# Attention softmax: the first five heads' exponential reads the score bank on ScalarE, with the negated maximum as its bias

## The chip, the cores and the metric

The kernel runs on one NeuronCore of a Trainium2 chip. The engines are PE (TensorE), DVE (VectorE), ACT (ScalarE), POOL (GpSimd) and SP (which issues DMAs). They run at the same time and meet at semaphores. The metric is the time on the device in microseconds (us), the median of several runs; lower is better.

## What is computed

A transformer of four layers (L0 to L3) works on x of two batches with 512 rows each and 128 features. Each layer has a cross attention with 16 heads over a context of 77 keys, and then a feed-forward part: two layers with fp8 products (L0, L2) and two mixtures of eight experts (L1, L3). The attention of layer 3, cut to what matters (the other layers differ in scale, biases and mask):

```python
Q = (feat1_query @ Wq.T).reshape(B, Nq, H, Dh).transpose(0, 2, 1, 3)
K = (feat2_key_value @ Wk.T).reshape(B, Nkv, H, Dh).transpose(0, 2, 1, 3)
V = (feat2_key_value @ Wv.T).reshape(B, Nkv, H, Dh).transpose(0, 2, 1, 3)
dots = jnp.einsum('bhqd,bhkd->bhqk', Q, K) / jnp.sqrt(jnp.float32(Dh))
dots = jnp.where(mask[:, None, None, :] == 0, jnp.float32(-1000000000.0), dots)
attn = jax.nn.softmax(dots, axis=-1)
out = jnp.einsum('bhqk,bhkd->bhqd', attn, V)
```

## The kernel before

A tile is 128 rows of x; there are eight in each layer and 32 in all, called tile 0 (first of L0) to tile 31 (last of L3) here. Two tiles make a unit: tiles 0 and 1, 2 and 3, and so on. Attention work on one tile k goes through these items:

- S. PE computes the scores of the 16 heads, 16 x 77 = 1232 columns, in three parts c = 0, 1, 2 of 5, 5 and 6 heads (`HEADS`, L1236, and in L1 and L3 the mask at L1238). Each part fills one of four PSUM banks, `SC`, taken in turn. Part c of tile k + 1 needs the bank of four parts before: its part 1 goes where part 0 of tile k was. DVE then reduces each part to a maximum for each head (L954), waits for its last reduction, and subtracts the maximum from each part, bank to `probs` in SBUF (L960, `scores_taken` after each). Here PE's wait at L1233 for a free bank is answered.
- X. ACT takes the exponential of `probs` in place, in two instructions of 770 and 462 columns (`HALVES`, L691): the first waits until two parts are subtracted, the second for the third.
- N. DVE sums each head's exponentials (L970, two instructions, one after each exponential), takes reciprocals (`rden`, L974), and POOL multiplies `probs` by them (L572).
- T. PE transposes `probs` in ten pieces (L1252) into the banks `TB`; ACT copies them to SBUF (`PT`, L702, L705).
- PV, once for each unit, PE: 20 matmuls with the values (L1265). ACT moves the result out (L714, in L1 L712), PE transposes it back (L1273), DVE adds it to x (L839, "back"). Then come normalisation (L816, L819, L822, POOL L567, L829), transposes (L1202), ACT copies (`xnT`, `xb`: L674, L676, L678), the feed-forward part (L1285 and ACT L720 or L724 in L0 and L2; L1294 and a router on DVE in L1 and L3), and the queries of the next layer (L1208, ACT L683 or L685).

All engines go through one list, `ORDER`, written by `_order`. In it S(k + 1) of PE comes before T(k). X has two places. For the second tile of a unit (odd k, "the tile that X runs ahead of") the list has X(k), PV, T(k - 1): on ACT the exponential comes first. For the first tile of a unit (even k) it has T(k - 1), the copies `xnT` and `Vp` (L660), and X(k) only then: on ACT the exponential stands behind them. Tile 0 has X early, and tile 17 has it behind copies. DVE has S(k), then what is due of normalisation, then N(k). `probs`, `mx`, `den` and `rden` have three buffers each.

Of the kernel before, what the change touches and what calls it, by code (L numbers as in the profile page):

```python
# [21 lines left out]
U = 4  # L22
# [5 lines left out]
NL = 4  # L28
HEADS = [(0, 5), (5, 10), (10, 16)]
HALVES = [(0, SK * HEADS[1][1]), (SK * HEADS[1][1], HK)]  # L30
CH = [(c, min(P, HK - c)) for c in range(0, HK, P)]
# [263 lines left out]
def build(nc, x_in, kv_in, sqw_in, col_in, row_in, w1_in, w2_in, w3_in, wo3_in, b13_in, mask3_in, k8_in,  # L295
          fb2_in, esel_in, out):
    with ExitStack() as ctx:
# [138 lines left out]
        scores_taken = sem("scores_taken")  # L436
        exp_ready = sem("exp_ready")
        rden_ready = sem("rden_ready")
        probs_ready = sem("probs_ready")
# [46 lines left out]
        def bank(item, c):  # L486
            return SC[(3 * (nth("S", *item) - 1) + c) % 4]

        def bank_of(key):
# [128 lines left out]
        def _(act):  # L618
# [15 lines left out]
            for item in ORDER:  # L634
# [52 lines left out]
                elif kind == "X":  # L687
                    k = nth(*item) - 1
                    for c, (k0, k1) in enumerate(HALVES):
                        act.wait_ge(scores_taken, 3 * k + 2 + c)  # L690
                        act.activation(probs[:, k % 3, k0:k1], probs[:, k % 3, k0:k1],  # L691
                                       ACT.Exp).then_inc(exp_ready, 1)
                elif kind == "T":
# [100 lines left out]
        def _(dve):  # L794
# [58 lines left out]
            for item in ORDER:  # L853
# [95 lines left out]
                elif kind == "S":  # L949
                    k = nth(*item) - 1  # L950
                    r = k % 3
                    for c, (h0, h1) in enumerate(HEADS):
                        dve.wait_ge(scores_full, 3 * k + c + 1)
                        ins = dve.tensor_reduce(mx[:, r, h0:h1], bank(item[1:], c)[:, 0:SK * (h1 - h0)]  # L954
                                                .rearrange("p (h k) -> p h k", k=SK), AX.X, ALU.max)
                    link(ins)
                    if k >= 3:
                        dve.wait_ge(pt_full, 3 * (k - 2))
                    for c, (h0, h1) in enumerate(HEADS):
                        dve.tensor_tensor(  # L960
                            probs[:, r, SK * h0:SK * h1].rearrange("p (h k) -> p h k", k=SK),
                            bank(item[1:], c)[:, 0:SK * (h1 - h0)].rearrange("p (h k) -> p h k", k=SK),
                            mx[:, r, h0:h1].rearrange("p (h a) -> p h a", a=1).broadcast_to([P, h1 - h0, SK]),
                            ALU.subtract).then_inc(scores_taken, 1)
                elif kind == "N":
                    k = nth(*item) - 1
                    r = k % 3
                    for c, (k0, k1) in enumerate(HALVES):
                        dve.wait_ge(exp_ready, 2 * k + 1 + c)
                        ins = dve.tensor_reduce(den[:, r, k0 // SK:k1 // SK],  # L970
                                                probs[:, r, k0:k1].rearrange("p (h k) -> p h k", k=SK),
                                                AX.X, ALU.add)
# [186 lines left out]
        def _(pe):  # L1159
            pe.wait_ge(ld_ident, 16)  # L1160
            pe.wait_ge(ld_kv, 16)
            for item in ORDER:
# [53 lines left out]
                elif kind == "S":  # L1216
# [13 lines left out]
                    for c, (h0, h1) in enumerate(HEADS):  # L1230
                        n = 3 * k + c
                        if n >= 4:
                            pe.wait_ge(scores_taken, n - 3)  # L1233
                        dst = bank(item[1:], c)[:, 0:SK * (h1 - h0)]
# [85 lines left out]
                elif kind == "moe1":  # L1320
# [19 lines left out]
                    if e0 == 0:  # L1340
                        if b == 0:
                            pe.wait_ge(ld_w1, 32)
                            pe.wait_ge(ld_small, 64)

                            pe.wait_ge(scores_taken, 3 * nth("S", 1, U - 1, UT - 1))
                            pe.wait_ge(pt_copied, 3 * nth("T", 1, U - 1, UT - 1))
                        pe.wait_ge(x_split, b + 1)
                        up(FT * E * b)
# [24 lines left out]
                elif kind == "moe3":  # L1373
                    _, b, e0, e1 = item
                    if b == 0 and e0 == 0:
                        pe.wait_ge(w3_split, 4)
                        pe.wait_ge(scores_taken, 3 * nth("S", 3, U - 1, UT - 1))

# [121 lines left out]
```

## Time and profile before

| | us |
|---|---|
| median of 3 runs | 608.83 |
| lowest and highest | 608.53, 611.72 |
| span of the profiled execution | 606.5 |

The page of the profile gives for each engine its busy time and its share of the span, then the chain of work that ended last, as shares by engine and by line. The attention of L0 and L1 lies between 26 and 185 us, the experts of L1 between 190 and 364 us, the attention of L2 and L3 between 366 and 534 us, and the experts of L3 behind it. The timeline lists instructions of an engine in order of start; "x3" is a run of three equal ones, with the time from the start of the first to the end of the last.

### The profile page before, as it was taken

The page shows a single profiled execution, that of the slowest core. Times are in us where ns is not written, and L with a number is a line of the kernel's source. Part 1 is how long each engine was busy: PE and PEld are TensorE (multiplying, and loading weights), DVE is VectorE, ACT ScalarE, POOL GpSimd, SP SyncE. Part 2 cuts the span into 40 slices and gives each one's busy share as a digit, 9 for nine tenths or more (in the row PEclk, how much of TensorE's full clock was granted, in tenths as well). Part 3 has the DMA queues.
Part 4 walks back from the last instruction along what each step waited for, and adds up shares of the span by engine and source line. Part 5 has one row for each costly group of instructions (what it writes and reads, how often), then busy time and mean ns, then how long its engine had stood idle before and what let it go on. Part 6 is the DMA issues. An engine that isn't in the chain of part 4 may idle for free.

```text
span 606.5 us, 6310 instructions
## 1 busy us (share of the span) xinstructions
PE 495.2 (82%) x2060; PEld 341.3 (56%) x2060; DVE 406.2 (67%) x939; ACT 230.8 (38%) x449; POOL 199.7 (33%) x133
## 2 busy tenths in 40 slices
PE   4867678789888999899898995885686678999894
PEld 3545455557666666555564662564554446677572
DVE  3989988977775454362555338787988976743454
ACT  3341554435534343364342432443442345302102
POOL 3215633353432325224242224552143334400001
PEclk9986999979997999899997998997987979899998
DMA  8900000000000000000003000000000000000000
GB/s 324 400 4 0 1 1 1 0 1 1 2 0 1 0 2 0 0 1 18 1 1 138 1 0 1 1 0 2 1 1 0 0 1 1 1 0 1 0 2 35
DMA packets 3055, 14.27 MB, mean 24 GB/s; under 512 B 720, under 2 KB 1104, under 8 KB 2640
## 3 DMA queue, kind: packets, MB, share of 16 engines
q1 hardware_dynamic: 2016, 12.97, 5.4%
q10 hardware_dynamic: 1008, 0.91, 0.5%
q8 instruction: 17, 0.28, 0.2%
q14 instruction: 14, 0.11, 0.1%
HBM read 13.35 MB, written 0.52 MB: 23 GB/s over the span
## 4 chain that ended last, share of the span: by engine, by line
PE 53%; DVE 27%; ACT 10%; issue 6%; POOL 2%; DMA 1%; POOLq 0%; SPq 0%; DVEq 0%; ACTq 0%
PE TB L1362 9%; PE SC L1236 7%; PE MB L1265 5%; DVE mx L954 4%; PE SC L1337 4%; PE SC L1336 4%; PE SC L1335 4%; DVE probs L960 4%; ACT probs L691 3%; PE TB L1252 3%; PE SC L1399 2%; PE SC L1401 2%; PE SC L1400 2%; ACT PT L702 2%; DVE PT L1100 2%
## 5 line engine op out<-in xcount | busy, mean ns | idle before, releaser
L572 POOL TENSOR_TENSOR probs<-probs,rden 128x1232 f32<-128x1232 f32 x32 | 72.3, 2258 | 163.1 <-DVE rden L974 163.1
L1100 DVE SCALAR_TENSOR_TENSOR PT<-SC,col,PT 128x512 f32<-128x512 f32 x64 | 48.0, 749 | 80.7 <-ACT PT L748 61.6
L1236 PE MATMUL SC<-Kp,xnT 128*128 128x385 f32 (+1 forms) x192 | 92.8, 595 | 6.3 <-ACT xnT L685 2.9
L1252 PE MATMUL TB<-sqw,probs 128*128 128x128 f32 x320 | 50.6, 293 | 47.5 <-ACT PT L702 34.8
L691 ACT ACTIVATE probs<-probs 128x770 f32<-128x770 f32 x64 | 42.2, 710 | 99.7 <-DVE probs L960 99.7
L1362 PE MATMUL TB<-PT,w 128*128 128x512 f32 x128 | 69.0, 621 | 10.6 <-DVE PT L1100 10.6
L1265 PE MATMUL MB<-PT,Vp 128*128 128x256 f32 (+1 forms) x320 | 74.8, 391 | 0.0
L1335 PE MATMUL SC<-x_part,w_hi 128*128 128x512 f32 x128 | 73.8, 576 | 0.0
L1252 PEld LDWEIGHTS TB<-sqw,probs 128*128 128x128 f32 x320 | 37.2, 145 | 64.1 <-ACT PT L702 42.4
L748 ACT ACTIVATE PT<-SC,col 128x512 f32<-128x512 f32 x64 | 43.9, 687 | 74.8 <-PE SC L1337 74.8
L1265 PEld LDWEIGHTS MB<-PT,Vp 128*128 128x128 f32 (+1 forms) x320 | 63.4, 199 | 14.4 <-issue 6.0
L702 ACT ACTIVATE PT<-TB 128x512 f32<-128x512 f32 (+1 forms) x96 | 43.5, 488 | 61.0 <-PE TB L1252 59.9
L567 POOL TENSOR_TENSOR rstd<-ve,mhalf 128x2 f32<-128x2 f32 (+1 forms) x40 | 29.3, 734 | 111.1 <-DVE ve L822 108.2
L954 DVE TENSOR_REDUCE mx<-SC 128x5 f32<-128x385 f32 (+1 forms) x96 | 52.4, 578 | 13.5 <-PE SC L1238 9.1
L1236 PEld LDWEIGHTS SC<-Kp,xnT 128*128 128x128 f32 x192 | 39.0, 223 | 30.1 <-issue 11.8
L970 DVE TENSOR_REDUCE den<-probs 128x10 f32<-128x770 f32 x64 | 47.8, 788 | 12.0 <-ACT probs L691 11.9
L1337 PE MATMUL SC<-x_part,w_lo 128*128 128x512 f32 x128 | 51.3, 401 | 0.0
L1336 PE MATMUL SC<-x_part,w_hi 128*128 128x512 f32 x128 | 51.3, 401 | 0.0
L960 DVE TENSOR_TENSOR probs<-SC,mx 128x385 f32<-128x385 f32 (+1 forms) x96 | 50.2, 579 | 1.1
L599 POOL TENSOR_TENSOR PT<-PT 128x512 f32<-128x512 f32 x14 | 18.0, 1282 | 92.8 <-DVE PT L1089 79.5
L556 POOL TENSOR_TENSOR w_lo<-w,w_hi 128x1024 fp32r<-128x1024 f32 x16 | 38.0, 2377 | 18.8 <-ACT w_hi L632 18.8
L1131 DVE SCALAR_TENSOR_TENSOR w_hi<-MB,w_lo 128x512 fp32r<-128x512 f32 x32 | 20.4, 685 | 24.9 <-PE MB L1382 24.9
(186 smaller groups left out, 768.1 us busy)
## 6 DMA issues: line engine op xcount, KB each, us to landing
w<-w_in SPq DMA_DIRECT2D x1, 4096.0 KB, 15.1
kv<-kv_in SPq DMA_DIRECT2D x4, 512.0 KB, 8.1
w<-w_in SPq DMA_DIRECT2D x1, 2048.0 KB, 19.6
kv<-w_in SPq DMA_DIRECT2D x1, 2048.0 KB, 7.6
sqw<-sqw_in SPq DMA_DIRECT2D x1, 808.0 KB, 12.4
x<-x_in SPq DMA_DIRECT2D x1, 512.0 KB, 3.8
out<-x SPq DMA_DIRECT2D x2, 256.0 KB, 2.0
row<-row_in ACTq DMA_DIRECT2D x1, 378.5 KB, 6.8
```

Source lines behind the costliest of these rows:

```text
L572: pool.tensor_tensor(pv, pv, rden[:, k % 3, :].rearrange("p (h a) -> p h a", a=1) .broadcast_to([P, H, SK]), ALU.mult).then_inc(probs_read ...
L691: act.activation(probs[:, k % 3, k0:k1], probs[:, k % 3, k0:k1], ACT.Exp).then_inc(exp_ready, 1)
L954: ins = dve.tensor_reduce(mx[:, r, h0:h1], bank(item[1:], c)[:, 0:SK * (h1 - h0)] .rearrange("p (h k) -> p h k", k=SK), AX.X, ALU.max)
L960: dve.tensor_tensor(probs[:, r, SK * h0:SK * h1].rearrange("p (h k) -> p h k", k=SK), bank(item[1:], c)[:, 0:SK * (h1 - h0)].rearrange("p ...
L1100: dve.scalar_tensor_tensor(out=gg[:, j % 2, :], in0=SC[2 * (j % 2)][:, :], scalar=col[:, bass.ds(e * 2 * FT + (COL["b1"][0] + j), 1)], in1 ...
L1236: ins = pe.matmul(dst, q, Kp[l % 2][:, u * B // U, SK * h0:SK * h1], start=True, stop=not masked)
L1252: ins = pe.transpose(TB[n % 2][0:m, P * (c - c0):P * (c - c0) + P], probs[:, k % 3, k0:k0 + m], ident)
L1265: ins = pe.matmul(ps[:, 0:UQ], Vp[0:m, l % 2, u * B // U, c, :], PT[0:m, half, c, :], start=(c == 0), stop=(c == len(CH) - 1))
L1335: pe.matmul(dst, hi, x_hi[b], start=True, stop=False)
L1336: pe.matmul(dst, hi, x_lo[b], start=False, stop=False)
L1337: ins = pe.matmul(dst, lo, x_hi[b], start=False, stop=True)
L1362: pe.matmul(TB[m % 2][:, :], w2[:, e, j, :], gg[:, n % 2, :], start=(j == 0), stop=(j == FT - 1)).then_inc(y_step, 1)
```

## The change

The part c = 0 (`BIASED` = 1 part, five heads) no longer goes through DVE's subtraction. DVE's maximum of this part is stored negated and announced at once (`max_ready`). ACT takes five exponentials of 77 columns, one for each head because the bias is one number per row, straight from the score bank to `probs`, with the negated maximum as bias, and announces `scores_read` after the fifth. The exponential of 770 columns becomes one of 385. PE's wait for the bank of part 0 is now on `scores_read` (`taken`). DVE's first reduction of a tile additionally waits that `mx` of three tiles before was read, and ACT waits that `probs` of three tiles before was transposed.

```diff
+        def taken(pe, n):
+
+            k, c = divmod(n, 3)
+            if c < BIASED:
+                pe.wait_ge(scores_read, BIASED * k + c + 1)
+            else:
+                pe.wait_ge(scores_taken, (3 - BIASED) * k + c - BIASED + 1)
...
                 elif kind == "X":
                     k = nth(*item) - 1
+                    r = k % 3
+                    if k >= 3:
+                        act.wait_ge(pt_full, 3 * (k - 2))
+                    for c in range(BIASED):
+                        act.wait_ge(max_ready, BIASED * k + c + 1)
+                        for h in range(*HEADS[c]):
+                            at = SK * (h - HEADS[c][0])
+                            ins = act.activation(probs[:, r, SK * h:SK * h + SK], bank(item[1:], c)[:, at:at + SK],
+                                                 ACT.Exp, bias=mx[:, r, h:h + 1])
+                        ins.then_inc(scores_read, 1)
                     for c, (k0, k1) in enumerate(HALVES):
-                        act.wait_ge(scores_taken, 3 * k + 2 + c)
-                        act.activation(probs[:, k % 3, k0:k1], probs[:, k % 3, k0:k1],
-                                       ACT.Exp).then_inc(exp_ready, 1)
+                        k0 = max(k0, SK * HEADS[BIASED][0])
+                        if k0 < k1:
+                            act.wait_ge(scores_taken, (3 - BIASED) * k + 2 + c - BIASED)
+                            act.activation(probs[:, r, k0:k1], probs[:, r, k0:k1], ACT.Exp).then_inc(exp_ready, 1)
...
                     for c, (h0, h1) in enumerate(HEADS):
                         dve.wait_ge(scores_full, 3 * k + c + 1)
+                        if c == 0 and k >= 3:
+                            dve.wait_ge(scores_read, BIASED * (k - 2))
                         ins = dve.tensor_reduce(mx[:, r, h0:h1], bank(item[1:], c)[:, 0:SK * (h1 - h0)]
-                                                .rearrange("p (h k) -> p h k", k=SK), AX.X, ALU.max)
+                                                .rearrange("p (h k) -> p h k", k=SK), AX.X, ALU.max,
+                                                negate=c < BIASED)
+                        if c < BIASED:
+                            ins.then_inc(max_ready, 1)
                     link(ins)
                     if k >= 3:
                         dve.wait_ge(pt_full, 3 * (k - 2))
-                    for c, (h0, h1) in enumerate(HEADS):
+                    for c, (h0, h1) in list(enumerate(HEADS))[BIASED:]:
...
                         if n >= 4:
-                            pe.wait_ge(scores_taken, n - 3)
+                            taken(pe, n - 4)
```

The two waits of PE ahead of the experts (L1345, L1377) become three calls of `taken`, for the three parts of the last tile.

## Rows read from the trace of the kernel before

**Rows 1.** The page: busy time of each engine, and the chain by engine.
```profile
PE 495.2 (82%) x2060; PEld 341.3 (56%) x2060; DVE 406.2 (67%) x939; ACT 230.8 (38%) x449; POOL 199.7 (33%) x133
...
PE 53%; DVE 27%; ACT 10%; issue 6%; POOL 2%; DMA 1%; POOLq 0%; SPq 0%; DVEq 0%; ACTq 0%
```

**Rows 2.** Groups by shape: line, operation, count | busy us, mean ns | idle before, releaser.
```profile
L748 ACT ACTIVATE PT<-SC,col 128x512 f32<-128x512 f32 x64 | 43.9, 687 | 74.8 <-PE SC L1337 74.8
L691 ACT ACTIVATE probs<-probs 128x770 f32<-128x770 f32 x32 | 27.0, 843 | 99.7 <-DVE probs L960 99.7
L691 ACT ACTIVATE probs<-probs 128x462 f32<-128x462 f32 x32 | 18.4, 576 | 0.0
L714 ACT ACTIVATE oT<-MB,col 128x256 f32<-128x256 f32 x12 | 5.5, 459 | 6.4 <-PE MB L1265 6.4
```

**Rows 3.** The same view, DVE's maximum and subtraction of five heads.
```profile
L954 DVE TENSOR_REDUCE mx<-SC 128x5 f32<-128x385 f32 x64 | 33.5, 550 | 8.8 <-PE SC L1238 5.4 <-PE SC L1236 2.8
L960 DVE TENSOR_TENSOR probs<-SC,mx 128x385 f32<-128x385 f32 x64 | 32.8, 554 | 1.1
```

**Rows 4.** Timeline around tile 5: start us, us, instruction [idle before <-releaser].
```profile
78.17 1.55 DVE L954 TENSOR_REDUCE mx<-SC 128x5 f32<-128x385 f32 x3
79.76 1.57 DVE L960 TENSOR_TENSOR probs<-SC,mx 128x385 f32<-128x385 f32 x3
80.82 1.32 ACT L691 ACTIVATE probs<-probs 128x770 f32<-128x770 f32 x2 [7.54 <-DVE probs L960]
...
82.05 0.46 ACT L714 ACTIVATE oT<-MB,col 128x256 f32<-128x256 f32 x1
82.40 1.39 ACT L702 ACTIVATE PT<-TB 128x512 f32<-128x512 f32 x3
...
83.96 0.28 ACT L663 ACTIVATE Vp<-MB 128x128 f32<-128x128 f32 x1
84.13 0.26 ACT L665 ACTIVATE Vp<-MB 80x128 f32<-80x128 f32 x1
```

**Rows 5.** Timeline around tile 2: its first sum waits for the exponential.
```profile
54.60 1.50 DVE L970 TENSOR_REDUCE den<-probs 128x10 f32<-128x770 f32 x2 [0.37 <-ACT probs L691]
```

**Rows 6.** Timeline around tile 4, exponential, sums and next copy.
```profile
70.60 1.33 ACT L691 ACTIVATE probs<-probs 128x770 f32<-128x770 f32 x2
...
71.48 1.49 DVE L970 TENSOR_REDUCE den<-probs 128x10 f32<-128x770 f32 x2
...
72.06 0.38 ACT L674 ACTIVATE xb<-MB 128x256 fp8e4<-128x256 f32 x1
```

**Rows 7.** Timeline: X(12), and part 1 of S(13), second row.
```profile
148.38 1.31 ACT L691 ACTIVATE probs<-probs 128x770 f32<-128x770 f32 x2
...
148.66 0.81 PE L1236 MATMUL SC<-Kp,xnT 128*128 128x385 f32 x2
```

**Rows 8.** Timeline: S(19), X(18), T(18) and ACT's L714.
```profile
388.04 2.24 PE L1236 MATMUL SC<-Kp,xnT 128*128 128x385 f32 x6
...
388.74 1.31 ACT L691 ACTIVATE probs<-probs 128x770 f32<-128x770 f32 x2
...
394.44 1.04 PE L1252 MATMUL TB<-sqw,probs 128*128 128x128 f32 x8
...
395.13 0.45 ACT L714 ACTIVATE oT<-MB,col 128x256 f32<-128x256 f32 x1
```

**Rows 9.** Timeline, ACT ahead of tile 15: a table load, and L712 behind X(15).
```profile
171.88 1.28 ACT L691 ACT_TABLE_LOAD   x1
...
175.22 0.36 ACT L712 ACTIVATE oT<-MB 128x256 f32<-128x256 f32 x1
```

**Rows 10.** Timeline around tile 24: exponential and sums.
```profile
448.98 1.31 ACT L691 ACTIVATE probs<-probs 128x770 f32<-128x770 f32 x2
...
450.26 1.49 DVE L970 TENSOR_REDUCE den<-probs 128x10 f32<-128x770 f32 x2
```

More of the change, by code:

```diff
@@ L29 @@
 HEADS = [(0, 5), (5, 10), (10, 16)]
+BIASED = 1
 HALVES = [(0, SK * HEADS[1][1]), (SK * HEADS[1][1], HK)]
@@ L437, in build @@
         exp_ready = sem("exp_ready")
+        max_ready = sem("max_ready")
+        scores_read = sem("scores_read")
         rden_ready = sem("rden_ready")
@@ L968, in _ @@
                     for c, (k0, k1) in enumerate(HALVES):
-                        dve.wait_ge(exp_ready, 2 * k + 1 + c)
+                        if BIASED < 2:
+                            dve.wait_ge(exp_ready, 2 * k + 1 + c)
+                        elif c == 0:
+                            dve.wait_ge(scores_read, BIASED * (k + 1))
+                        else:
+                            dve.wait_ge(exp_ready, k + 1)
                         ins = dve.tensor_reduce(den[:, r, k0 // SK:k1 // SK],
@@ L1343, in _ @@
                             pe.wait_ge(ld_small, 64)
-                            pe.wait_ge(scores_taken, 3 * nth("S", 1, U - 1, UT - 1))
+                            for c in range(3):
+                                taken(pe, 3 * (nth("S", 1, U - 1, UT - 1) - 1) + c)
                             pe.wait_ge(pt_copied, 3 * nth("T", 1, U - 1, UT - 1))
@@ L1376, in _ @@
                         pe.wait_ge(w3_split, 4)
-                        pe.wait_ge(scores_taken, 3 * nth("S", 3, U - 1, UT - 1))
+                        for c in range(3):
+                            taken(pe, 3 * (nth("S", 3, U - 1, UT - 1) - 1) + c)
                     def share(e):
```

## The prediction

> **What bounds the kernel now.** I read the page first: PE is busy for 82% of the span, DVE for 67%, ACT for 38%, and the chain that ended last runs through all three in turn, 53%, 27% and 10% [rows 1]. So no engine's sum decides, and 32 tiles have to be followed one by one. Nothing of the experts' parts changes; what counts is the attention of L0 to L3. Second I read the chain in order of time there, and third the timeline around each tile, for two things: which engine waits ahead of X, and what comes next behind X on ACT.
>
> Two kinds of tile come out. At 17 early tiles (the odd ones but 1 and 17, and 0, 2 and 16) ACT stands idle until DVE has subtracted: ahead of X(5) for 7.54 us [rows 4]. DVE's maxima, two subtractions, ACT's two exponentials, and then L714, L702 and PE's transposes are one chain. At the other 15, the late tiles, X starts when ACT comes round to it, after the copies of T(k - 1), and DVE has long subtracted; the sums then start at the end of the first exponential (70.60 + 0.84 against 71.48) [rows 2, 6]. ACT is not busy, but it is in the way there.
>
> **The price of five small exponentials.** No row shows an exponential of 77 columns with a bias from SBUF. The nearest: L714, an ACTIVATE with a bias per row from PSUM, 256 columns, 0.459 us, and L748, the same with Gelu and 512 columns, 0.687 us [rows 2]. The slope of ACT is about 0.85 ns a column: (843 - 576) / 308 = 0.87 by the exponentials, (687 - 459) / 256 = 0.89 by these two [rows 2]. Taking 179 columns off L714 at 0.82 to 0.89 leaves 0.30 to 0.31 us. Instructions follow each other sooner than they last: L702 starts 0.35 us after L714, L663's successor 0.17 us after it (82.05 to 82.40, 83.96 to 84.13) [rows 4], about 0.10 us less than their duration. That gives 0.20 to 0.22 us apart; I take 0.22, so five take 1.10 us, and the last ends 0.10 later. Lower end: the 0.17 of L663, which has no bias and 128 columns, less 51 columns, 0.13 us. Upper end: no overlap at all, 0.32 us.
>
> The Trainium skill, page "ScalarE: Activation LUTs", section "What ACT_TABLE_LOAD costs", prices such an instruction with a bias operand at 280 ns + 0.833 ns a column, and lets neighbours overlap by 93 ns: for 77 columns 0.25 us apart. By that price the sum below would be an estimated 2 us higher, 610.2 us. For L714's 256 columns the page's price is 0.49 us, where the row has 0.459, so it errs to the dear side here.
>
> **What goes and comes at each tile.** Let s be the start of the first subtraction.
> Removed on DVE: one subtraction of 385 columns. Two starts are some 0.48 us apart (1.57 us for three, less two, of which the last is the larger and ends it; X starts 1.06 us after s, behind two) [rows 4]. So DVE is done 0.48 us sooner, 32 times 0.48 = 15 us of its 406 [rows 1, 3].
> Halved on ACT: 770 columns to 385. The two exponentials took 1.23 us until ACT's next start (80.82 to 82.05) [rows 4], 0.75 and 0.48; 385 columns cost 0.42, so the pair costs 0.90. With the five: 2.00 us in place of 1.23.
>
> Early tile (ACT idle). The first maximum ends at s - 1.05, 0.55 us [rows 3] after the start of three, and the five exponentials are issued by s + 0.1, under the other two maxima: hidden. Their cover would be gone if ACT were busy until then. The exponential of 385 columns starts at s + 0.58, behind one subtraction; the last at s + 1.12, behind the second; ACT's next start is s + 1.60. Before it was s + 2.29 (79.76 to 82.05) [rows 4]: 0.69 us gained. Where the sums waited for the exponential, as at tile 2 [rows 5], they start at s + 1.12 and not s + 1.94: 0.82 gained. What is late next there is the two subtractions themselves.
>
> Late tile (ACT behind its copies). X starts at the same time t. ACT's next copy starts at t + 2.00, not t + 1.23: 0.77 lost. The sums start at t + 1.64 (1.10 + 0.51 + 0.03), not t + 0.87: 0.77 lost where they waited for ACT. Behind them are rden, POOL's multiplication and DVE's normalisation. DVE's gain of 0.48 counts only where nothing on ACT's path is later.
>
> The added waits: DVE's on `mx` of three tiles before and ACT's on `probs` of three tiles before are long answered. PE's wait for the bank of part 0 is the real one. At a late tile DVE freed it early; now it is held until t + 1.23, and behind PE's wait stand the rest of S(k + 1), PV and T(k). At tile 12, part 1 of S(13) started at 148.66, and X(12) at 148.38 [rows 7]: the bank is free at 149.61, 0.95 us of stall. At tile 18, S(19) started at 388.04, its second part 0.65 later at 388.69, X(18) at 388.74 [rows 8]: free at 389.97, 1.28 us of stall. L714 behind it started at 395.13, and could have at 394.44 + 0.20 [rows 8], so 0.79 of it arrives. At the 12 other late tiles that matter, part 1 came after t + 1.23.
>
> **The sum along the chain**, tile by tile (+ is lost):
> L0: tile 0, -0.69. Tile 2, -0.82 (the chain goes by DVE's sums) [rows 5]. Tile 3, -0.69. Tiles 4 and 6, +0.77 each [rows 6]. Tiles 5 and 7, -0.69 each. Tile 1 is covered: POOL and DVE come later.
> L1: tile 8, -0.45: its sums wait for DVE's keys, and DVE is 0.48 sooner. Tile 9, -0.69. Tile 10, +0.77. Tile 12, +0.95. Tile 14, +0.77. Tiles 11 and 13 gain nothing, PE's 20 matmuls of PV end later than X. Tile 15 gains 0.04 only: ACT loads a table from 171.88 for 1.28 us [rows 9], which takes the cover from the five exponentials; with +0.77 from tile 14 they start at 173.95, and L712 at 175.95 in place of 175.22 [rows 9], +0.73 for both tiles.
> L2: tile 16, -0.48 (DVE). Tile 17, +0.77. Tile 18, +0.79. Tiles 20 and 22, +0.77 each. Tiles 21 and 23, -0.69 each. Tile 19 is in 18's term.
> L3: tiles 24 and 26, +0.36 each: the sums started at 450.26 behind DVE, now at 448.98 + 1.64 = 450.62 [rows 10]. Tiles 25 and 27, -0.69 each. Tile 28, -0.48: PE and DVE decide. Tile 29 none. Tile 30, +0.54: its copy L678 waited 0.2 for PE, so 0.77 less that. Tile 31, -0.48.
>
> Gains: 0.69 x 9 = 6.21 (tiles 0, 3, 5, 7, 9, 21, 23, 25, 27), 0.82, 0.45, 0.48 x 3 = 1.44, 0.04: 8.96. Losses: 0.77 x 7 = 5.39 (4, 6, 10, 14, 17, 20, 22), 0.95, 0.79, 0.36 x 2 = 0.72, 0.54: 8.39. Net -0.57 us. Against the profiled execution that is a span of 605.9 for 606.5; the median of 608.83 stands 2.3 above that span, which start and end cost in both kernels. Forecast: 608.83 - 0.57, some 608.2 us.
>
> The small exponentials' distance enters at 13 places (the seven at 0.77, and tiles 12, 15, 18, 24, 26, 30) five times each, so 10 ns more are 0.65 us more. Its lower end, 0.13, gives 608.2 - 5.9 = 602.3; its upper, 0.32, gives 614.7.
>
> **The rivals.**
> First, faster: ACT's longer block at late tiles is covered. For it: ACT is busy for 38% only [rows 1]. Against it: rows 6, where sums and copies stand right behind X. If half of the losses, 4.2 us, were covered, or the exponentials came every 0.15 us (-4.6), the time would be 604.
> Second, slower: the bank of part 0 is held by ACT's queue, and PE stalls. It decides wherever part 1 of S(k + 1) comes before t + 1.23. I have priced two places; the margin is only 0.2 to 0.4 us at tiles 20 and 28. Whatever lengthens the five lengthens the hold and ACT's block alike: at 0.32 us apart it is 5 x 0.10 x 13 = 6.5, or 614.7, and half of that together with a stall at tiles 20 and 28 gives 611.5 to 612. The skill's 0.25 us, named above, lies on the way to it.
> Third, the change does not do what it says: the five exponentials don't run under the maxima, but behind them, ACT being late by the signal. Then each of the nine gains of 0.69 falls to 0.48 at most, +1.9 us, and the time is 610.1.
> DVE as a new bound is none: it loses work.
>
> **How the numbers follow.** Forecast and third rival, both inside 0.5% of the time: 0.62. First rival 0.20, second 0.18. A half percent is 3.04 us, about what a measurement of this kernel can tell from no change: faster is below 605.8, slower above 611.9. Range: 603.8 to 612.3, which leaves out the outer parts of both ends of the exponentials' price.
>
> **What would show it.** Right: L691 has five short instructions a tile, 0.32 us each and 0.22 apart; at tile 5 L714 starts 1.60 us behind the first subtraction; at tile 4 the next copy starts 2.00 behind X; S(13) and S(19) show a wait of PE for ACT of about 1 us; DVE's busy time is 18 us lower (32 subtractions of 0.554), ACT's higher by 32 x (5 x 0.32 - 0.33) = 41. Wrong: the exponentials cost under 0.15 or over 0.27; PE waits for L691 at more tiles; DVE's instructions that run long beside POOL's fall otherwise, at 2 us each; or PE's granted clock moves over the attention.

## The result, and the profile after

| | before, us | after, us |
|---|---|---|
| median of 15 runs each, taken in turns | 609.49 | 605.73 |
| lowest and highest | 606.20, 612.36 | 604.46, 608.53 |
| span of the profiled execution | 606.5 | 606.6 |

The ratio is 0.9942, with an interval of 0.9923 to 0.9961: 3.5 us less, between 2.4 and 4.7. The profiled execution of after was one of its longest (608.47 us). A second profile of the same kernel, taken in E4, has a span of 603.1, 3.4 under that of before. Of the 3.5 us between the two, 2.1 lie ahead of the first scores (28.92 for 26.78), where PE's first matmul waits longer for the DMA of `kv`, until 9.94 us for 8.42 (7.67 in the profile of before). Where a stretch is compared below, it is that second profile; what happens at one tile is the same in both.

The page of the kernel after, the lines of [rows 1]:

```profile
PE 496.7 (82%) x2060; PEld 340.7 (56%) x2060; DVE 391.3 (64%) x907; ACT 258.5 (43%) x609; POOL 199.6 (33%) x133
...
PE 56%; DVE 24%; ACT 12%; issue 6%; DMA 1%; POOL 1%; POOLq 0%; SPq 0%; DVEq 0%; ACTq 0%
```

DVE lost 14.9 us of its 406.2 and ACT gained 27.7. The prediction had 18 and 41. Both counts were full durations, and the page counts the time in which neighbours overlap once.

Groups by shape of the kernel after, ACT's and DVE's instructions on `probs`, against [rows 2, 3]:

```profile
L707 ACT ACTIVATE probs<-SC,mx 128x77 f32<-128x77 f32 x160 | 37.9, 332 | 65.4 <-DVE mx L978 65.3
L987 DVE TENSOR_TENSOR probs<-SC,mx 128x385 f32<-128x385 f32 x32 | 17.9, 559 | 1.1
L714 ACT ACTIVATE probs<-probs 128x385 f32<-128x385 f32 x32 | 17.2, 539 | 5.4 <-DVE probs L987 5.4
```

The small exponential lasts 332 ns, dearer than the 0.30 to 0.31 us extrapolated from [rows 2]. The distance between two, which is what the sum uses, comes out the other way, and the late tile shows it.

Timeline of the kernel after around tile 5, an early one, against [rows 4] (start, duration, instruction, idle before and its releaser):

```profile
79.86 1.56 DVE L978 TENSOR_REDUCE mx<-SC 128x5 f32<-128x385 f32 x3
80.50 1.19 ACT L707 ACTIVATE probs<-SC,mx 128x77 f32<-128x77 f32 x5 [5.53 <-DVE mx L978]
81.46 1.10 DVE L987 TENSOR_TENSOR probs<-SC,mx 128x385 f32<-128x385 f32 x2
82.05 1.14 ACT L714 ACTIVATE probs<-probs 128x385 f32<-128x385 f32 x2 [0.35 <-DVE probs L987]
83.09 0.46 ACT L736 ACTIVATE oT<-MB,col 128x256 f32<-128x256 f32 x1
```

The five start 0.64 us after the first maximum and are over before the first subtraction has ended; ACT idles 0.35 us behind them. ACT's next work starts 83.09 - 81.46 = 1.63 us behind the first subtraction, where 1.60 was predicted and 2.29 stood before.

The same view around tile 4, a late one, against [rows 6]:

```profile
71.69 1.18 ACT L707 ACTIVATE probs<-SC,mx 128x77 f32<-128x77 f32 x5
...
72.73 1.03 ACT L714 ACTIVATE probs<-probs 128x385 f32<-128x385 f32 x2
73.32 1.50 DVE L1002 TENSOR_REDUCE den<-probs 128x10 f32<-128x770 f32 x2 [1.36 <-ACT probs L714]
73.62 0.41 ACT L685 ACTIVATE xb<-MB 128x256 fp8e4<-128x256 f32 x1
```

Five take 72.73 - 71.69 = 1.04 us, 0.208 each, against the 1.10 that I took. The sums start 1.63 us behind X (1.64 predicted, 0.88 before), so 0.75 is lost on their way. The next copy is 1.93 us behind X (2.00 predicted). Before it was 1.46 behind and not 1.23 (70.60 to 72.06 in [rows 6]), because it waited for PE there. So on the copy's way this tile loses 0.47 and not 0.77; at tile 6, where the copy followed X by 1.22 (89.75 to 90.97), it loses 0.71. The Trainium skill, page "ScalarE: Activation LUTs", section "What ACT_TABLE_LOAD costs", gives by its rule 0.344 us for the duration and 0.25 for the distance. The duration agrees within 4% (332 ns), but two neighbours here overlap by 0.12 us, not 0.093, so its 610.2 us was too dear.

The two stalls at the bank of part 0, PE's scores of S(13) with X(12), then S(19) with X(18), against [rows 7, 8]:

```profile
147.35 0.81 PE L1268 MATMUL SC<-Kp,xnT 128*128 128x385 f32 x2
...
147.88 1.17 ACT L707 ACTIVATE probs<-SC,mx 128x77 f32<-128x77 f32 x5
...
149.11 0.91 PE L1268 MATMUL SC<-Kp,xnT 128*128 128x385 f32 x2 [0.78 <-ACT probs L707]
...
388.69 0.81 PE L1268 MATMUL SC<-Kp,xnT 128*128 128x385 f32 x2
...
389.38 1.19 ACT L707 ACTIVATE probs<-SC,mx 128x77 f32<-128x77 f32 x5
...
390.62 1.69 PE L1268 MATMUL SC<-Kp,xnT 128*128 128x385 f32 x4 [1.12 <-ACT probs L707]
```

Both are where they were expected. The second part of S(13) would have followed the first by 0.81 us (147.35 to 148.16) and starts at 149.11, 0.95 later; that of S(19) would have started at 388.69 + 0.65 = 389.34 and starts at 390.62, 1.28 later. These are the two numbers predicted, and so is the hold: PE starts 149.11 - 147.88 = 1.23 and 390.62 - 389.38 = 1.24 us behind X (1.23), X being at 147.88 and 389.38. The five are 0.06 shorter than assumed, the signal to PE as much longer. Over the whole kernel the list of waits has PE behind ACT's small exponentials only five times:

```profile
ACT probs L707 <- DVE mx L978: 65.3, 15, 8.1
...
PE SC L1268 <- ACT probs L707: 5.3, 5, 2.0
```

The other three waits were not priced. The longest, 2.01 us at S(3), stands where PE waited 2.27 us for DVE before; those at S(2) and S(17) are 0.65 and 0.70 us.

So the steps looked at here have their priced size, but for the copy at tile 4, and yet the sum, -0.57 us, is not what the runs say. The distance of 0.208 accounts for some of it: 13 places x 5 x 0.012 = 0.78 us, so -1.35. The other 2 us had to be looked for elsewhere.

### The profile page after: what moved, and what is told of

Its sections match the earlier page's. It is cut to its first block, busy times and chain, and to the rows that moved or that the text cites. A ratio compares the mean times of both kernels' runs of the same rounds, so it can differ in the third digit from the quotient of the medians.

```text
span 606.6 us, 6498 instructions
## 1 busy us (share of the span) xinstructions
PE 496.7 (82%) x2060; PEld 340.7 (56%) x2060; DVE 391.3 (64%) x907; ACT 258.5 (43%) x609; POOL 199.6 (33%) x133
## 4 chain that ended last, share of the span: by engine, by line
PE 56%; DVE 24%; ACT 12%; issue 6%; DMA 1%; POOL 1%; POOLq 0%; SPq 0%; DVEq 0%; ACTq 0%
PE SC L1268 9%; PE TB L1395 9%; PE MB L1297 6%; PE SC L1369 4%; PE SC L1367 4%; PE SC L1368 4%; PE TB L1284 4%; DVE mx L978 3%; ACT PT L724 3%; ACT probs L714 2%; DVE den L1002 2%; PE SC L1433 2%; PE SC L1435 2%; ACT probs L707 2%; PE SC L1434 2%
## 5 line engine op out<-in xcount | busy, mean ns | idle before, releaser
L1268 PE MATMUL SC<-Kp,xnT 128*128 128x385 f32 (+1 forms) x192 | 96.7, 615 | 9.8 <-ACT probs L707 5.3
L1395 PE MATMUL TB<-PT,w 128*128 128x512 f32 x128 | 67.7, 611 | 10.7 <-DVE PT L1132 10.7
L1367 PE MATMUL SC<-x_part,w_hi 128*128 128x512 f32 x128 | 72.4, 566 | 0.0
L707 ACT ACTIVATE probs<-SC,mx 128x77 f32<-128x77 f32 x160 | 37.9, 332 | 65.4 <-DVE mx L978 65.3
L1268 PEld LDWEIGHTS SC<-Kp,xnT 128*128 128x128 f32 x192 | 39.7, 228 | 36.2 <-issue 13.7
L1368 PE MATMUL SC<-x_part,w_hi 128*128 128x512 f32 x128 | 50.7, 396 | 0.0
L714 ACT ACTIVATE probs<-probs 128x385 f32<-128x385 f32 x64 | 34.2, 570 | 5.7 <-DVE probs L987 5.4
```

Source lines behind the costliest of these rows:

```text
L707: ins = act.activation(probs[:, r, SK * h:SK * h + SK], bank(item[1:], c)[:, at:at + SK], ACT.Exp, bias=mx[:, r, h:h + 1])
L1268: ins = pe.matmul(dst, q, Kp[l % 2][:, u * B // U, SK * h0:SK * h1], start=True, stop=not masked)
L1367: pe.matmul(dst, hi, x_hi[b], start=True, stop=False)
L1368: pe.matmul(dst, hi, x_lo[b], start=False, stop=False)
L1395: pe.matmul(TB[m % 2][:, :], w2[:, e, j, :], gg[:, n % 2, :], start=(j == 0), stop=(j == FT - 1)).then_inc(y_step, 1)
```

## The experiments

All ratios are to the kernel before, with their interval. The figures in brackets are the lowest and highest run.

### E1 to E4: the parts of the change apart

E1 lets only the 17 early tiles use the new path, E2 only the 15 late ones. The constant `BIASED` becomes a function of the tile; the counts of the semaphores follow it.

```diff
-BIASED = 1
+EARLY = (0, 2, 3, 5, 7, 9, 11, 13, 15, 16, 19, 21, 23, 25, 27, 29, 31)
+def parts(k):
+    return 1 if k in EARLY else 0      # E1
+    return 0 if k in EARLY else 1      # E2
...
-                    for c in range(BIASED):
-                        act.wait_ge(max_ready, BIASED * k + c + 1)
+                    for c in range(parts(k)):
+                        act.wait_ge(max_ready, reads(k) + c + 1)
```

> ACT reads the score bank only at the 17 early tiles (0, 2, 3, 5, 7, 9, 11, 13, 15, 16, 19, 21, 23, 25, 27, 29, 31); the 15 late tiles have DVE's three subtractions and the two long exponentials as before. Theory of the prediction (gains of 0.69 at early tiles, losses at late tiles): the gains that stand at early tiles remain (0.69 x 9, 0.82, 0.48 twice, 0.04, and 0.69 more at tile 15, whose table load is met sooner), the losses go: 8.0 to 8.7 us faster than before, ratio 0.986 to 0.987. Rival (late tiles are covered, the gain of the change comes from both kinds): about the same as the changed kernel, ratio 0.993 to 0.995. Rival (the measured gain of 3.5 us is TensorE's clock falling otherwise): anything, without relation to the next run.

> ACT reads the score bank only at the 15 late tiles. Theory of the prediction: losses of about 0.70 us (with 0.21 us for one small exponential, as the trace of the changed kernel has it) at seven tiles, 0.9 and 0.7 at tiles 12 and 18, 0.3 at 24 and 26, less 0.45 at tiles 8 and 28: 5.5 to 7 us slower than before, ratio 1.009 to 1.012. Rival (late tiles are covered by other work): ratio 0.998 to 1.003. Together with the run of the early tiles alone it should add up to the change, ratio 0.994.

Measured: E1 596.21 us (595.13, 597.37), ratio 0.9775, 0.975 to 0.9801: 13.7 us less. E2 619.7 (618.51, 621.04), ratio 1.0166, 1.0138 to 1.0193: 10.1 more. Both signs are as expected and both sizes are larger. Together they give -3.6 us, the result of the whole change (-3.5). So the change is a sum of two opposite parts, and both are larger than priced: each lies outside the range that was expected of it. Of the prediction's terms, 9 x 0.69 + 0.82 + 2 x 0.48 + 0.04 = 8.03 us belong to E1's tiles, and 13.7 came, 1.7 times as much. E2's tiles have the losses, less what DVE gives at tiles 8 and 28: 8.39 - 0.45 - 0.48 = 7.46, or 6.7 at the measured distance, and 10.1 came, 1.5 times as much. The first rival, that late blocks are covered, falls with E2.

E3 takes all five heads in one exponential, with the first head's maximum as the bias of all five. It computes another softmax, but only ACT's block changes.

```diff
-                        for h in range(*HEADS[c]):
-                            at = SK * (h - HEADS[c][0])
-                            ins = act.activation(probs[:, r, SK * h:SK * h + SK], bank(item[1:], c)[:, at:at + SK],
-                                                 ACT.Exp, bias=mx[:, r, h:h + 1])
+                        h0, h1 = HEADS[c]
+                        ins = act.activation(probs[:, r, SK * h0:SK * h1], bank(item[1:], c)[:, 0:SK * (h1 - h0)],
+                                             ACT.Exp, bias=mx[:, r, h0:h0 + 1])
```

> The changed kernel with one exponential of 385 columns for part 0, under the bias of the first head of the part, in place of five with a bias each: four heads of each part 0 are taken under the wrong maximum, so what this shows is the price of splitting alone. The block of the part on ACT is then 0.45 us and not 1.04 us. Theory of the prediction (13 places at late tiles where the block's length is on the path): 13 x 0.6 = 7.7 us faster than the changed kernel, ratio to before 0.981 to 0.983. Rival (late blocks are covered): within 2 us of the changed kernel, ratio 0.990 to 0.994.

Timeline of E3 around tile 4, ACT:

```profile
70.55 0.58 ACT L706 ACTIVATE probs<-SC,mx 128x385 f32<-128x385 f32 x1
...
71.02 1.01 ACT L713 ACTIVATE probs<-probs 128x385 f32<-128x385 f32 x2
...
71.91 0.39 ACT L685 ACTIVATE xb<-MB 128x256 fp8e4<-128x256 f32 x1
```

Measured: 599.69 us (597.34, 601.13), ratio 0.9842, 0.9815 to 0.9868. Part 0 now holds ACT for 0.47 us in place of 1.04, and 13 places x 0.57 = 7.4 us were to be won over the whole change; 6.2 were. So ACT's block at late tiles is on the path for most of its length, and the loss is the price of five instructions where one would do.

E4 is the kernel after once more, without any edit, to see how far one profile of it can be trusted.

> The changed kernel once more, for a second profiled execution. Ratio 0.993 to 0.996. If TensorE's clock in the profiled executions is what moves single runs by 2 us and more, the stretches of the attention differ between this profile and the first one by 1 to 2 us at places where six matmuls of a tile's scores take 4.5 us in one and 2.3 us in the other, while the distances between X, the sums and the next copy on ACT are equal to 0.05 us.

Measured: 605.94 us (604.41, 606.42), ratio 0.9934, 0.991 to 0.9958. The time repeats; the span of the profile doesn't (603.1 for 606.6). The difference lies in stretches whose instructions are equal: 2.1 us of it ahead of the first scores, as said, the rest behind them. In the first profile S(18) lasted 4.47 us for six matmuls, in the second it did not, and before it was 2.3. Durations of PE's matmuls come at two sizes, so I looked at the clock.

The granted clock of PE over S(10) to S(12), a stretch in which the priced edits cost 0.77 us (tile 10): before, E4, and E1 (stretch, us, busy of PE, PEld, DVE, ACT, POOL with counts, granted clock, share of the DMA engines, GB/s):

```profile
121.92:142.82 20.90, 18.55 (x85) 12.88 (x85) 16.87 (x38) 8.09 (x19) 11.65 (x7) 0.85 0.00 1
```

```profile
119.21:139.53 20.32, 17.21 (x86) 12.31 (x85) 16.85 (x37) 10.01 (x31) 12.36 (x7) 0.92 0.00 1
```

```profile
117.88:136.08 18.20, 15.58 (x87) 11.53 (x85) 16.83 (x38) 9.07 (x26) 10.98 (x7) 1.00 0.00 1
```

PE's work is the same, and takes 18.55, 17.21 and 15.58 us. 1.00 is the upper level, 2.4 GHz; 0.85 is a mean of it and the lower one, 1.2 GHz. After gets this stretch 0.58 us shorter although 0.77 was lost in it; E1, where no priced gain lies in it, gets it 2.70 us shorter. That is beyond the scatter: with the code of before, this stretch takes 19.81 to 20.91 us in five profiles, and 18.20 or 18.21 in the four that have the new path at L1's early tiles and not at tile 10 (E1, E6, E8, E12).

Stretches of the profiles, us, from the start of the scores of one tile to those of another (T: start of the transposes); "priced" is what the prediction's terms give for after. The last column is the scatter: the same stretch in the profiles of those of E5, E6, E7, E9 and E11 (below) in which its code is that of before, but for ACT's added wait.

| | before | E4 (after) | E4 less before | priced | E1 | other profiles, code of before |
|---|---|---|---|---|---|---|
| start to S(0) | 26.38 | 26.78 | +0.40 | 0 | 26.38 | 26.30 to 26.77 |
| S(0) to S(4) | 39.13 | 37.18 | -1.95 | -2.20 | 37.42 | 39.10 to 41.51 |
| S(4) to S(10) | 56.41 | 55.25 | -1.16 | -0.98 | 54.08 | 56.85 to 57.09 |
| S(10) to S(12) | 20.90 | 20.32 | -0.58 | +0.77 | 18.20 | 19.81 to 20.91 |
| S(12) to T(15) | 36.89 | 39.97 | +3.08 | | 36.92 | 36.90 to 39.72 |
| T(15) to S(16), experts | 186.09 | 182.92 | -3.17 | | 186.06 | 181.69 to 186.38 |
| the last two together | 222.98 | 222.89 | -0.09 | +1.68 | 222.98 | 220.93 to 223.28 |
| S(16) to S(24) | 77.17 | 78.20 | +1.03 | +1.24 | 76.09 | 77.38 to 79.71 |
| S(24) to T(31) | 85.38 | 84.39 | -0.99 | -1.08 | 80.03 | 82.81 to 85.25 |
| T(31) to end, experts | 78.12 | 78.11 | -0.01 | 0 | 80.38 | 78.09 to 79.82 |

Four of the six stretches that the sum touches agree within 0.25 us (the experts of L1 and what lies ahead of them counted as one). In the other two E4 is 1.35 and 1.77 us shorter than the terms say. But a stretch scatters by as much as 2.5 us without any edit (the experts alone by 4.7), and in both of these two E4 lies inside the scatter. So the agreement is in part luck, and the two profiles can't say in which stretch the missing 2 us were won. The experts of L1, whose code is untouched, show what goes with such scatter. Two windows of them, before and E4:

```profile
250.00:262.00 12.00, 11.28 (x34) 7.25 (x35) 5.14 (x9) 5.98 (x9) 3.61 (x2) 0.86 0.00 0
```

```profile
250.00:262.00 12.00, 11.62 (x42) 7.49 (x41) 4.99 (x8) 7.64 (x10) 5.78 (x4) 1.00 0.00 1
```

The two don't cover exactly the same work, but the clock can be compared: part of the time at the lower level before, none in E4. The new theory: the edits move the length of PE's idle times by tenths of a microsecond, these decide which stretches run at the lower level, and so both gains and losses arrive enlarged, in places far from the edit. It is a theory at this point; the scatter between profiles of equal code fits it as well as the edits do.

### E5 to E7, E11: one layer at a time

If the gain were the priced one, early tiles of one layer alone would bring its own terms. E5 has the new path in the early tiles of L0, E6 in those of L1, E7 in L3, E11 in L2, everything else as in E1.

```diff
-    return 1 if k in EARLY else 0
+    return 1 if k in EARLY and k < 8 else 0          # E5
+    return 1 if k in EARLY and 8 <= k < 16 else 0    # E6
+    return 1 if k in EARLY and k >= 24 else 0        # E7
+    return 1 if k in EARLY and 16 <= k < 24 else 0   # E11
```

> ACT reads the score bank only at L0's early tiles 0, 2, 3, 5 and 7; all others as before. By the prediction's prices the chain gains 0.69 x 4 + 0.82 = 3.6 us, of which tile 0 gave only 0.3 in the run of all early tiles: 3.2 us, ratio 0.994 to 0.996. Theory now (TensorE's granted clock adds to a gain where PE restarts at its half level between attention items, mostly in L1 and L3): here little is added, since of L0's scores only S(5) ran at the half level before: 2.5 to 4.5 us faster. Rival (all gains are 1.6 times what was priced, whatever the layer): 5 us or more, ratio under 0.992.

> Only L1's early tiles 9, 11, 13 and 15 biased. By the prediction's prices 0.69 us is gained (tile 9 alone; at 11 and 13 PE's values end later than X). Theory of the clock: in the profile of the kernel before, S(10), S(11) take 3.9 and 4.3 us where 2.6 is full speed; in the run of all early tiles both take 2.6, so 2 to 4 us are gained, ratio 0.993 to 0.997. Rival (prices as predicted): ratio 0.998 to 1.000.

> Only L3's early tiles 25, 27, 29 and 31 biased. By the prediction's prices 0.69 + 0.69 + 0 + 0.48 = 1.9 us gained, ratio 0.997. Theory of the clock: S(24), S(26), S(28), S(31) took 3.9 to 5.1 us where 2.6 is full speed; each that starts at full speed adds 1.3 to 1.8 us, so 3 to 6 us gained, ratio 0.990 to 0.995. The profile should then have fewer slow ones of these than four.

> Only L2's early tiles 16, 19, 21 and 23 biased. By the prices, 0.48 + 0.69 + 0.69 with nothing at 19 where PE's values end later: 1.9 us faster, ratio 0.997. If the four layers' own runs add up to the run of all early tiles (13.8 us, of which L0, L1 and L3 alone gave 2.7, 3.2 and 0.2), this one gives 7.7, ratio 0.987. Theory of the clock (a gain in one stretch moves where the half level falls in the next ones, so the parts don't add up): 1 to 4 us, ratio 0.993 to 0.998.

| | us | ratio | interval | less than before, us |
|---|---|---|---|---|
| E5, L0 | 606.01 | 0.9955 | 0.9928 to 0.9981 | 2.7 |
| E6, L1 | 605.95 | 0.9947 | 0.9919 to 0.9974 | 3.2 |
| E11, L2 | 607.54 | 0.9957 | 0.9933 to 0.9981 | 2.6 |
| E7, L3 | 609.35 | 0.9997 | 0.9963 to 1.0032 | 0.2 |

E5, E6 and E11 came out in the range that the theory of the clock gave, but in E5 and E11 the priced gain (3.2 and 1.9 us) lies inside the interval too, so they don't decide. E6 does: 0.69 us were priced for L1's early tiles (tile 9), and 3.2 came (1.6 to 4.9). Its S(10) to S(12) is E1's, to the hundredth:

```profile
124.03:142.23 18.20, 15.58 (x86) 11.53 (x85) 16.84 (x38) 9.08 (x26) 10.97 (x7) 1.00 0.00 1
```

E6 also shows the clock at work in one kernel: its runs at a mean granted clock of 0.936 and 0.937 took 602.24 to 603.73 us, those at 0.925 to 0.930 took 607.59 to 609.08.

E7 missed what the theory of the clock expected, a ratio of 0.990 to 0.995; the priced 0.997 lies inside its interval. In its profile S(24) to T(31) is 82.25 us for 85.38, more than priced. The experts behind it, from T(31) to the end, before and E7:

```profile
528.35:606.47 78.12, 66.63 (x288) 48.45 (x288) 35.42 (x92) 10.79 (x19) 3.47 (x4) 0.97 0.02 7
```

```profile
525.60:605.92 80.32, 69.06 (x288) 50.38 (x288) 35.36 (x91) 10.83 (x19) 3.48 (x4) 0.92 0.02 7
```

The same 288 matmuls are busy for 69.06 in place of 66.63 us at a clock of 0.92 instead of 0.97, and 2.2 of the 3.1 us are gone. E7's edit is not needed for this: E11, whose code from S(24) on is that of before, has 82.81 and 79.82 us for the two stretches. Of the eleven profiles without the fill of E9, E10 and E12, five have S(24) to T(31) under 83 us (E1, E3, E7, E8, E11), and each of them has a last stretch of 79.7 to 80.6; of the six with 84 us or more, five have 78.1, and E2 (87.83) has 79.82. So a short stretch here and a lower clock in the next mostly come together; why is not shown.

The four parts sum to 8.7 us, near the 8.0 that were priced for all of these tiles, where all of them together bring 13.7. They don't add up: the gap is 5.0 us, with an interval of some 4 us either way. E11, which was to supply the remainder of 7.7, brought 2.6. What a layer's edit is worth seems to depend on what the other layers do.

### E8: two parts instead of one

At early tiles ACT still idles under the maxima, so part 1 might go the same way.

```diff
-    return 1 if k in EARLY else 0
+    return 2 if k in EARLY else 0
```

> At the 17 early tiles ACT takes two parts (ten heads) from the bank by ten small exponentials, at the late tiles none. DVE loses a second subtraction (0.48 us), but the ten exponentials start with the first maximum and last 2.1 us, to 1.05 us behind the start of the one subtraction left: ACT's next start is at s + 1.53 in place of s + 1.60, the sums start at s + 1.2 in place of s + 1.12. Expected: within 0.3% of the run with one part at the early tiles (596.2), ratio to before 0.974 to 0.980; where DVE's subtraction is on the path (tiles 16, 31) 0.5 us more each.

Timelines around tile 5, E1 and then E8:

```profile
76.43 1.56 DVE L1000 TENSOR_REDUCE mx<-SC 128x5 f32<-128x385 f32 x3
...
79.65 0.46 ACT L758 ACTIVATE oT<-MB,col 128x256 f32<-128x256 f32 x1
```

```profile
76.05 1.56 DVE L1000 TENSOR_REDUCE mx<-SC 128x5 f32<-128x385 f32 x3
76.69 2.26 ACT L729 ACTIVATE probs<-SC,mx 128x77 f32<-128x77 f32 x10 [5.53 <-DVE mx L1000]
...
78.77 0.66 ACT L736 ACTIVATE probs<-probs 128x462 f32<-128x462 f32 x1
...
79.25 0.55 ACT L758 ACTIVATE oT<-MB,col 128x256 f32<-128x256 f32 x1
```

Measured: 599.08 us (596.2, 601.62), ratio 0.9838, 0.9801 to 0.9876, above the expected range. DVE saves a second subtraction, but ten small exponentials hold ACT for 78.77 - 76.69 = 2.08 us, and its next work comes 3.20 us after the first maximum starts, against 3.22 in E1. ACT has become the bound of the chain, so nothing can be won at this tile. Why the whole is about 2.9 us slower than E1 stays open.

### E9, E10, E12: the clock held up by hand

This tests whether PE's idle time costs time by what follows it. PE idles at the ends of T(20), T(22), T(24) and T(26), 5.6, 3.0, 4.5 and 4.5 us before the last two transposes, waiting for ACT. There it gets matmuls that compute nothing needed, into a bank that is free at that time; their output is overwritten. (The trace has 58 of the 62: one record of each fill is missing.) E9 puts them into the kernel before, E10 into after, E12 into E1.

```diff
+FILL = {20: 20, 22: 10, 24: 16, 26: 16}
...
+                        if g == 2 and k in FILL:
+                            pe.wait_ge(scores_taken, 3 * k + 3)
+                            for _ in range(FILL[k]):
+                                pe.matmul(SC[(3 * k + 2) % 4][:, :], ones3[:, :],
+                                          esel[:, 0:4, :].rearrange("p e n -> p (e n)"), start=True, stop=True)
```

(In E10 and E12 the wait is `taken(pe, 3 * k + 2)`.)

> The kernel before, with PE given matmuls without use (20, 10, 16 and 16 of 512 columns, into a score bank that is free) in the idle time ahead of the last transposes of T(20), T(22), T(24) and T(26), where it sat idle for 5.6, 3.0, 4.5 and 4.5 us. Theory (a granted clock at its half level behind idle time of PE is what the extra gains and losses are made of): S(24), S(26) and S(28), 3.9, 4.4 and 4.7 us in the profile of before, come down to 2.6 to 3.0, as do the transposes and products just ahead of them, and the time is 3 to 6 us lower, ratio 0.990 to 0.995. Rival (the level has nothing to do with PE's idle time, or the fill collides with what follows): those scores stay at 3.7 to 5 us and the time is the same or up to 2 us longer, ratio 0.999 to 1.004.

> The changed kernel with the same fill. Its idle time at these four places was 5.9, 3.5, 4.6 and 4.6 us. Theory of the clock: S(24), S(26), S(28) go from 5.1, 3.5 and 4.3 us to 2.6 to 3.0, and the time is 3 to 6 us below the changed kernel's 605.9, ratio to before 0.984 to 0.990. Rival: ratio 0.993 to 0.997.

> ACT reads the bank at the 17 early tiles only, as in the first run, with the fill of PE's idle time. Its idle time at the four places was 5.0, 2.3, 2.1 and 3.8 us, so the fill of 16 at T(24), some 3.4 us, may run over by 1 us. Theory of the clock: 1 to 4 us below the 596.2 us of the early tiles alone, ratio 0.971 to 0.976; rival: 596 to 598.

| | us | without the fill | ratio to before | interval |
|---|---|---|---|---|
| E9, before filled | 605.06 | 609.8 | 0.9925 | 0.9898 to 0.9952 |
| E10, after filled | 599.82 | 605.94 | 0.982 | 0.9783 to 0.9858 |
| E12, E1 filled | 590.22 | 596.21 | 0.9695 | 0.9646 to 0.9744 |

PE's timeline around the end of T(24) and S(26), before and then E9:

```profile
463.37 0.69 PE L1252 MATMUL TB<-sqw,probs 128*128 128x128 f32 x2 [4.46 <-ACT PT L702]
...
465.81 1.65 PE L1236 MATMUL SC<-Kp,xnT 128*128 128x385 f32 x2 [0.26 <-ACT xnT L683]
...
467.58 1.49 PE L1236 MATMUL SC<-Kp,xnT 128*128 128x385 f32 x2
```

```profile
458.81 3.40 PE L1252 MATMUL SC<-esel,ones 128*128 128x512 bf16 x15
463.23 0.44 PE L1258 MATMUL TB<-sqw,probs 128*128 128x128 f32 x2 [1.02 <-ACT PT L703]
...
464.79 0.91 PE L1237 MATMUL SC<-Kp,xnT 128*128 128x385 f32 x2
...
465.71 0.81 PE L1237 MATMUL SC<-Kp,xnT 128*128 128x385 f32 x2
```

And the granted clock from that point on, before and E9:

```profile
463.37:470.25 6.88, 6.62 (x18) 3.75 (x19) 4.63 (x17) 1.62 (x5) 3.71 (x3) 0.56 0.00 0
```

```profile
463.23:467.50 4.27, 4.08 (x18) 2.24 (x19) 3.77 (x14) 1.72 (x5) 2.94 (x2) 1.00 0.00 0
```

Behind an idle time of 4.46 us the same 18 matmuls are busy for 6.62 us at 0.56, nearly all at 1.2 GHz; behind one of 1.02 us they are busy for 4.08 at 1.00. Scores of two matmuls take 1.65 and 1.49 us against 0.91 and 0.81. So PE's idle time costs twice here, once itself and once in what follows. The Trainium skill, page "TensorE: Matmul & The Clock Gate", section "What's actually happening", says that the throttled clock is the default and that activity releases it; the two rows bear that out. S(24), S(26) and S(28), 3.9, 4.4 and 4.7 us before, take 2.66 us in all three filled kernels, as the theory had it; S(31), ahead of which nothing is filled, stays at 5.1 in E9.

By the medians the fill is worth 4.7, 6.1 and 6.0 us on the three kernels. E10 and E12 are set against runs of other rounds; by their ratios to before it is 6.9 and 4.9. Both came out below the range expected of them. The fill adds work to PE and takes nothing off any chain: the last two transposes of T(24) start 4.47 us after the end of the eight ahead of them with it and 4.46 without it. So the level behind PE's idle time is a cause of time here, shown by a run and not only argued.

It is not shown that the 2 us that the prediction lacks come from there. If holding the clock at these four places took the surplus away, after would have to be some 1.4 us ahead of before when both are filled, and E1 8.0. They are 5.2 (E10 and E9) and 14.8 (E12 and E9), no nearer to the prices than the 3.5 and 13.7 without the fill. But the four places are a part only: even filled, the mean clock is 0.94 to 0.95.

What speaks for the clock as the source of the surplus is the mean granted clock that each run has. Medians over the runs; "withheld" is an estimate from them, (1 - clock) times the span, the time at full clock that was not granted. It is an upper bound for the time lost, as some of it falls where PE is idle or off the chain.

| | clock | withheld, us | against before | surplus over the prices, us |
|---|---|---|---|---|
| before | 0.926 | 45 | | |
| after | 0.929 | 43 | -2 | -2 |
| E1, early tiles | 0.940 | 36 | -9 | -6 |
| E2, late tiles | 0.918 | 51 | +6 | +3 |

The surplus has the sign of the difference in all three, grows with it, and stays within it. That is a relation over three kernels; it doesn't prove which of the two comes first.

E12 is faster than before by 18.6 us and than after by 15.5.

## Why the prediction was right, and where it was wrong

*Two kinds of tile.* Right. E1 (-13.7) and E2 (+10.1) have opposite signs, and it is by their place in ACT's queue that the tiles were told apart.

*Five small exponentials, 0.22 us apart.* 0.208 measured, inside the bounds of 0.13 and 0.32: a miss of 5% on a term that enters 65 times, 0.78 us.

*0.69 gained at an early tile, 0.77 lost at a late one.* 1.63 us for 1.60 predicted at tile 5, 1.93 for 2.00 at tile 4. At the late tile all of the difference is the distance above. The loss itself was read too high at tile 4 for the copy behind X: 0.47, as [rows 6] already had its start 1.46 us behind X and not 1.23. The sums there lose 0.75.

*Bank stalls at tiles 12 and 18.* Right in place and size (0.95 and 1.28 us). Two waits came that were not priced, 0.65 us at S(2) and 0.70 at S(17); the narrow margins at tiles 20 and 28 held, so the second rival decided nowhere else that mattered.

*Table load at tile 15.* Right; the five start 1.30 us behind the load's start, as priced, and the cover of the five was gone, as this timeline of ACT after shows against [rows 9]:

```profile
173.67 1.28 ACT L707 ACT_TABLE_LOAD   x1
174.97 1.19 ACT L707 ACTIVATE probs<-SC,mx 128x77 f32<-128x77 f32 x5
```

*The third rival*, that the exponentials don't overlap the maxima: fallen. They start 0.64 us behind the first maximum's start, under the other two.

*The first rival*, that late blocks are covered: fallen with E2. The measured 605.73 lies nearer to its 604 than to the forecast, but not for its reason.

*The sum.* This is the step that failed: "Net -0.57 us", forecast 608.2. With the measured distance it is -1.35. What remains, some 2 us of the 3.5, is not in any tile's term. PE's clock is its likely source (E6, E9 and the runs' own clocks speak for it), but no run shows it for these 2 us. The sum took each of PE's durations as the trace of before had it, and before has PE at either level in places that a shift of a few tenths of a microsecond moves. The last clause of the prediction, "or PE's granted clock moves over the attention", named it as something that could go wrong, and gave it no price and no chance. It should have been a rival: the windows of before already read 0.85 over S(10) to S(12) and 0.56 behind T(24), and a full level there would have been 2 to 3 us each.

The other weakness is the form of the sum: two sums of 8.96 and 8.39 us, subtracted from each other. As E1 and E2 measured them, the first is off by a factor of 1.7 and the second by 1.4 (1.5 with the measured distance). That the time still lies inside the range is in part luck: the gains came 5.7 us and the losses some 3.4 us larger than priced, and these two misses largely cancel. The result was faster by 0.58%, just outside "within 0.5%", to which most of the chance went. Bounds for the net have to come from the two sums, not from one instruction's price.

What stays open: whether the clock is all of the missing 2 us, how E1's 5 to 6 us beyond its priced gain divide among single idle times, why E8 falls behind E1, and why E5 to E7 and E11 add up to only 8.7 us of 13.7. E6 gives a reason to be careful: its S(0) to S(4), where its code is that of before, took 41.51 us in the profile for 39.13, and so did E9's, whose code is fully that of before up to T(20) (41.39). So one profile alone can't settle 2 us.

## What to carry to other kernels

Price a moved step by what its engine does at that time, tile by tile: the same edit was worth 13.7 us where ACT idled and cost 10.1 where ACT was behind, and the version that is used only in the first kind beat both kernels (596.21 us). Split one instruction into five only where they run under other work. And before a sum of small terms is trusted, read PE's granted clock by stretch: where it is well under 1.00 behind an idle time, shortening or filling that idle time is a change of its own, worth some 5 to 7 us here for 62 unneeded matmuls, more than the whole net of the change that was priced. And before a stretch of one profile is set against that of another, see how far it moves between profiles of equal code.

## What the hardware showed unexpectedly

- An ACTIVATE of 77 columns from PSUM, with a bias per row, lasts 332 ns but follows its like every 208 ns; one of 385 columns lasts 580 ns (E3).
- The 18 matmuls behind T(24) are busy for 6.62 us at a granted clock of 0.56 after 4.46 us of idling, and for 4.08 us at 1.00 when matmuls of 512 columns that last 3.40 us were put into that idle time.
- A gain in one stretch can come with a lower clock in the next: E7's profile has 3.1 us less up to T(31) and 2.2 more behind it, over 288 unchanged matmuls at 0.92 for 0.97. E11 shows the same pair without an edit there.
- Profiles of one kernel can differ by 3.5 us (606.6 and 603.1) while its medians are 605.73 and 605.94; 2.1 us of that lie ahead of the first scores, behind the wait for a DMA. With equal code, S(0) to S(4) took 39.10 to 41.51 us in five profiles.
